# Ending the load of a graph network in another order: last streamed parts together, weights prepared in two places

**Profiler page.** One profiled execution on the slowest core, in us unless ns is written; L12 is line 12 of the kernel. 1 busy time (PEld: TensorE's weight loads), 2 busy tenths in 40 slices (PEclk: granted clock), 3 DMA queues, 4 the chain that ended last, 5 costly groups with the idle time before them and its releaser, 6 DMA issues.

```text
span 955.5 us, 11832 instructions
## 1 busy us (share of the span) xinstructions
PE 919.7 (96%) x4678; PEld 462.8 (48%) x4678; DVE 507.6 (53%) x1065; ACT 312.6 (33%) x420; POOL 140.9 (15%) x175
## 2 busy tenths in 40 slices
PE   3899999989989999999999999999999999999997
PEld 1455545544444454554545454554545454554544
DVE  4554444446899767585746347273646441222315
ACT  5776677732544213130212214141313310100101
POOL 2112222123232101010111022122100000000000
PEclk9899999999999999999999999999999999999999
DMA  9999999965764775644363276465554385465521
GB/s 370 384 371 375 384 349 404 372 191 214 293 221 166 276 307 189 238 169 176 110 242 111 88 309 219 166 228 203 191 206 154 129 356 198 176 220 180 165 96 45
DMA packets 65655, 220.71 MB, mean 231 GB/s; under 512 B 4416, under 2 KB 43072, under 8 KB 44096
## 3 DMA queue, kind: packets, MB, share of 16 engines
q1 hardware_dynamic: 56480, 182.73, 52.5%
q0 software_dynamic: 5312, 33.56, 8.9%
q10 hardware_dynamic: 3808, 3.67, 1.2%
HBM read 163.32 MB, written 56.62 MB: 230 GB/s over the span
## 4 chain that ended last, share of the span: by engine, by line
PE 68%; DMA 17%; DVE 6%; ACT 5%; issue 2%; SPq 1%; POOL 1%; ACTq 0%; DVEq 0%
PE bank L835 57%; DMA arena<-in_adj 15%; PE bank L785 6%; ACT field L919 4%; PE bank L678 3%; DMA x_between_layers<-arena 1%; DVE arena L1245 1%; DVE stats L1067 1%; PE bank L852 1%; DVE arena L1261 1%; DMA field<-s_slabs 1%; ACT arena L968 1%; DVE field L1293 0%; DMA arena<-in_x 0%; DVE arena L1314 0%
## 5 line engine op out<-in xcount | busy, mean ns | idle before, releaser
L835 PE MATMUL bank<-field 128*128 128x512 fp8e4 x2688 | 586.1, 379 | 1.1 <-DVE field L1297 0.6
L835 PEld LDWEIGHTS bank<-field 128*128 128x128 f16 x2688 | 262.8, 98 | 312.1 <-DVE field L1297 1.1
L678 PE MATMUL bank<-field 128*128 128x512 fp8e4 x1024 | 232.7, 385 | 1.1 <-DVE field L1114 1.1
L678 PEld LDWEIGHTS bank<-field 128*128 128x128 f16 x1024 | 101.5, 99 | 117.9 <-issue 6.8
L919 ACT ACTIVATE field<-arena,tiny 128x2048 fp8e4<-128x2048 f32 x64 | 128.1, 2001 | 51.9 <-DMA arena<-in_adj 51.7
L1344 DVE TENSOR_TENSOR arena<-bank,arena 128x512 f32<-128x512 f32 x48 | 33.0, 690 | 185.7 <-PE bank L835 125.6
L1010 ACT ACTIVATE arena<-arena,pooled_unit 128x512 f16<-128x512 f32 x47 | 32.6, 718 | 175.2 <-DVE arena L1344 113.5
L1002 ACT COPY arena<-bank 128x512 f32<-128x512 f32 x36 | 20.5, 586 | 207.3 <-PE bank L835 207.3
L968 ACT ACTIVATE arena<-arena,ln_bias,ln_scale 128x256 f32<-128x256 f32 x96 | 49.8, 589 | 68.6 <-DVE ln_bias L1273 68.6
L1349 DVE SCALAR_TENSOR_TENSOR arena<-arena,pooled_unit 128x512 f16<-128x512 f32 x47 | 34.2, 750 | 63.1 <-ACT arena L1010 63.1
L785 PE MATMUL bank<-slots,arena 128*128 128x256 f16 x576 | 67.0, 273 | 0.7 <-DVE arena L1451 0.7
(11 more groups left out here) (113 smaller groups left out, 531.0 us busy)
## 6 DMA issues: line engine op xcount, KB each, us to landing
arena<-in_adj SPq DMA_DIRECT2D x64, 1024.0 KB, 7.1
field<-s_slabs SPq DMA_DIRECT2D x60, 1024.0 KB, 5.0
s_slabs<-field POOLq DMA_DIRECT2D x24, 1024.0 KB, 4.9
x_between_layers<-arena SPq DMA_DIRECT2D x24, 512.0 KB, 3.3
arena<-x_between_layers SPq DMA_DIRECT2D x24, 512.0 KB, 5.0
arena<-in_x SPq DMA_DIRECT2D x8, 512.0 KB, 4.5
s_slabs<-field SPq DMA_DIRECT2D x4, 1024.0 KB, 6.4
raw_blocks<-field SPq DMA_DIRECT2D x4, 1024.0 KB, 8.9
```

The source lines that it names most:

```text
L678: done = nc.tensor.matmul(bank_[:, :], g[:, j, s, c * P:(c + 1) * P], columns(ch, j), start=(first and s == 0), stop=(last and s == 1))
L835: done = nc.tensor.matmul(bank[BANK_OF[k]][:, :], t_at(layer, b)[:, T_PLACE[k], q, h, :], rhs[:, CHUNKS[layer - 1][b] * CT + q, :], start= ...
```

**Timings so far.**

| | us |
|---|---|
| median of 3 runs | 955.91 (955.30 to 958.52) |
| profiled execution, its time | 957.34 |
| profiled execution, its span | 955.5 |
| TensorE matmul busy | 919.7 (96% of the span) |
| VectorE busy | 507.6 (53%) |
| ScalarE busy | 312.6 (33%) |

**Task.**

```python
deg = maximum((adj != 0).sum(-1), 1.0)
h = maximum(layernorm(x), 0); x = x + leaky_relu(An0 @ concat(h[:2048] @ Wr, h[2048:] @ Wd) + b0)
h = maximum(layernorm(x), 0); x = x + ((dis[:, None] * adj * dis) @ h) @ W1.T + b1
h = maximum(layernorm(x), 0); x = x + tanh((An2 @ h) @ W2.T + b2)
h = maximum(layernorm(x), 0); x = x + relu((An3 @ h + h) @ W3 + b3)
# An0, An2, An3: adj + I, scaled by roots of degrees on both sides
```

**Patch.**

- TensorE does the streamed parts of the last two tiles one behind the other, then turns the largest values (L723), then does the last burst of partial sums, and turns chunk 0's result (`untranspose(0)`) before L725 rather than within chunk 3.
- VectorE no longer takes the last partial sum first: it makes the degree scales, reduces the weights and makes the small diagonal before it.
- The weights' load waits for one converted transfer less, and goes to a place 1,024 words further on, with the third weight behind the stores of partial sums.
- The parts of the projection weights are not made there. The weights are loaded a second time into `w_again`, in layer 0's third chunk pair; ScalarE makes the high parts and VectorE the scales and the low parts in the first step of layer 1. The scales that need only the degrees' roots are made behind the first `scale`.
- One temporary area of the fourth pair (`passing`) moves to make room.

```diff
--- before.py
+++ after.py
@@ -156,7 +156,7 @@
 
         def passing(b):
 
-            first = (b + 1) * T_BYTES if b < NC else 4 * REGION + 2 * T_BYTES
+            first = (b + 1) * T_BYTES if b < NC - 1 else 4 * REGION + 2 * T_BYTES
             return field[:, first:first + CT * C * 4].bitcast(F32)
 
         def t_pair(b):
@@ -164,6 +164,9 @@
 
         def t_one(b):
             return passing(b)[:, 0:CHUNK].rearrange("p (q m) -> p q m", q=CT)
+
+
+        w_again = field[:, SPARE:SPARE + 3 * KT * C * 4].bitcast(F32).rearrange("p (l k n) -> p l k n", l=3, k=KT)
 
         arena = sb("arena", [P, 4 * (N // 2)], F32)
         stage = arena[:, 0:STAGES * (N // 2)].rearrange("p (s n) -> p s n", s=STAGES)
@@ -183,7 +186,7 @@
         update = part(4 * CW, CW).rearrange("p (t c) -> p t c", t=CT)
         g_low = part(5 * CW, CW).rearrange("p (t c) -> p t c", t=CT)
         g_top = part(6 * CW, CW).rearrange("p (t c) -> p t c", t=CT)
-        w_raw = part(4 * CW, 3 * KT * C).rearrange("p (l k n) -> p l k n", l=3, k=KT)
+        w_raw = part(5 * CW, 3 * KT * C).rearrange("p (l k n) -> p l k n", l=3, k=KT)
         partial_out = part(6 * CW, CW).rearrange("p (b n) -> p b n", b=2)
         partial_in = part(7 * CW, CW).rearrange("p (k n) -> p k n", k=KT)
         w_in_raw = part(7 * CW, 2 * KT * C).rearrange("p (w k n) -> p w k n", w=2, k=KT)
@@ -300,7 +303,10 @@
         maxes_diag_made = sem("maxes_diag_made")
         maxes_made = sem("maxes_made")
         pooled_unit_made = sem("pooled_unit_made")
+        w_unit_made = sem("w_unit_made")
+        w_proj_high = sem("w_proj_high")
         w_proj_made = sem("w_proj_made")
+        proj_in_again = sem("proj_in_again")
         acc_done = sem("acc_done")
         tiny_made = sem("tiny_made")
         dinv_made = sem("dinv_made")
@@ -391,8 +397,10 @@
                 if k == 2:
                     sp.dma_start(x_pairs[:, 1], x_in_pairs[1]).then_inc(x_pair_in[1], 16)
 
-            sp.wait_ge(a8_made, 2 * T)
+            sp.wait_ge(a8_made, 2 * T - 1)
             for k, w in enumerate((w3, w2t, w1t)):
+                if k == 2:
+                    sp.wait_ge(partial_stored[0], 16 * ((len(stored) + 1) // 2))
                 sp.dma_start(w_raw[:, k], w.rearrange("(k p) n -> p k n", p=P)).then_inc(proj_in, 16)
             for b in range(2):
                 sp.dma_start(x[:, b], rows_of(x_in, b)).then_inc(x_in_sb[b], 16)
@@ -429,6 +437,7 @@
                 layer, c, k = product_named(28 + m)
                 if m == 0:
                     sp.wait_ge(t_lo, 6 * NC)
+                    sp.wait_ge(w_proj_made, 1)
                 elif m < SLOTS:
                     left = (3, 1, 5, 6)[m - 1]
                     sp.wait_ge(product_done, product_at(1, NC - 1, left) + 1)
@@ -461,6 +470,10 @@
                         load_x(0, i + 1, s)
                     if i == 0 and s == 0:
                         spill_raw(1)
+                    if i == 2 and s == 0:
+                        has_been_stored(sp, 4, 1)
+                        for k, w in enumerate((w3, w2t, w1t)):
+                            sp.dma_start(w_again[:, k], w.rearrange("(k p) n -> p k n", p=P)).then_inc(proj_in_again, 16)
             store_x(0, NC - 1, 1)
             for layer in range(1, 4):
                 for i in range(NC):
@@ -679,6 +692,13 @@
                                             start=(first and s == 0), stop=(last and s == 1))
                 return done
 
+            def stream(j):
+                pe.wait_ge(diag_added, j + 1)
+                for ch in range(STREAMED):
+                    for c in range(KT):
+                        last = pool_half(acc(ch)[c], ch, c, j, j == 0, j == T - 1)
+                last.then_inc(streamed, 1)
+
             def partial_burst(behind, steps):
                 for u, j in steps:
                     ch, c, first, n = UNITS[u]
@@ -706,23 +726,21 @@
                         transpose_h(i + 1)
                 for b in range(2):
                     j = 2 * i + b
+                    if j == T - 1:
+                        break
                     if i == 0:
                         pe.wait_ge(g0_made, weighed(j))
                         if b == 1:
                             transpose_h(1)
-                    pe.wait_ge(diag_added, j + 1)
-                    for ch in range(STREAMED):
-                        for c in range(KT):
-                            last = pool_half(acc(ch)[c], ch, c, j, j == 0, j == T - 1)
-                    last.then_inc(streamed, 1)
+                    stream(j)
+                    if j == T - 2:
+                        stream(T - 1)
+                        pe.wait_ge(maxes_part_made, 2)
+                        nc.tensor.transpose(input_bank[0:4, 0:P], maxes_part[:, :], ident[:, :]).then_inc(maxes_turned, 1)
                     partial_burst(j, bursts[j])
                     if b == (i == 0) and i + 1 < T // 2:
                         input_product(i + 1)
-                    if j == T - 2:
-                        pe.wait_ge(maxes_part_made, 2)
-                        nc.tensor.transpose(input_bank[0:4, 0:P], maxes_part[:, :], ident[:, :]).then_inc(maxes_turned, 1)
-            pe.wait_ge(maxes_diag_made, 1)
-            nc.tensor.matmul(maxes_all[:, :], power[0:4, :], maxes_diag[0:4, :], start=True, stop=True).then_inc(maxes_made, 1)
+            partial_burst(T - 1, bursts[T - 1])
 
             def untranspose(ch):
                 if ch < STREAMED:
@@ -739,7 +757,10 @@
                                                    pooledT[:, ch % 2, k, q * P:(q + 1) * P], ident[:, :])
                 done.then_inc(y_done, 1)
 
-            untransposed_behind = {(3, 12): 0, (3, 20): 1, (3, 30): 2}
+            untranspose(0)
+            pe.wait_ge(maxes_diag_made, 1)
+            nc.tensor.matmul(maxes_all[:, :], power[0:4, :], maxes_diag[0:4, :], start=True, stop=True).then_inc(maxes_made, 1)
+            untransposed_behind = {(3, 20): 1, (3, 30): 2}
             for ch in range(STREAMED + 1, NCH):
                 first = min(first_left.get((ch, c), 0) for c in range(KT))
                 untransposed_behind[ch, min(first + (14 if ch == 5 else 10), T - 1)] = ch - 1
@@ -771,6 +792,8 @@
 
             def project(layer, i, s):
                 n = NCH * (layer - 1) + 2 * i + s
+                if n == 0:
+                    pe.wait_ge(w_proj_made, 1)
                 pe.wait_ge(pooled_lo, 2 * n + 2)
                 pe.wait_ge(y_read, NCH + n)
                 if layer == 3 and s == 0:
@@ -853,7 +876,6 @@
                                                    diag_parts[:, i, half, q, k * P:(k + 1) * P], ident[:, :])
                 done.then_inc(diag_turned, 1)
 
-            pe.wait_ge(w_proj_made, 1)
             for layer in range(1, 4):
                 for i in range(NC):
                     left = ORDER
@@ -1040,6 +1062,13 @@
                     t_high_both(b)
                 copy_sum(g_, 4)
                 copy_sum(g_, 3)
+                if g_ == 0:
+                    act.wait_ge(proj_in_again, 16 * 3)
+                    act.wait_ge(w_unit_made, 1)
+                    act.wait_ge(partial_copied, len(UNITS))
+                    for l in range(3):
+                        nc.scalar.activation(w_proj[:, l, 0], w_again[:, l], ACT.Copy, scale=w_unit[:, 1, l:l + 1]) \
+                            .then_inc(w_proj_high, 1)
                 copy_sum(g_, 1)
                 high(g_, 0, 1, sum_12, 5)
                 high(g_, 0, 0, sum_11, 6)
@@ -1162,10 +1191,6 @@
                 weigh(2 * i + 1, 1 if i == 0 else 2)
                 for u in ended_in[2 * i - 1] if i > 0 else []:
                     take_partial(u)
-            for j in (T - 2, T - 1):
-                for u in ended_in[j]:
-                    take_partial(u)
-
             def conv(i, k):
 
                 a11, a12, a21, a22 = [at.bitcast(I32) for at in blocks_at(i)]
@@ -1195,10 +1220,6 @@
             V.tensor_scalar(deg[:, :], deg1[:, :], -1.0, 1.0, ALU.add, ALU.max).then_inc(deg_made, 1)
             dve.wait_ge(deg_made, 1)
             V.tensor_reduce(maxes_part[:, 3:4], deg[:, :], AX.X, ALU.max).then_inc(maxes_part_made, 1)
-            dve.wait_ge(proj_in, 16 * 3)
-            V.tensor_reduce(maxes_part[:, 0:3], w_raw.rearrange("p l k n -> p l (k n)"), AX.X, ALU.max,
-                            apply_absolute_value=True).then_inc(maxes_part_made, 1)
-
             V.tensor_scalar(out_scale[:, 0, 0:H], dinv1[:, 0:H], wmax[:, 0:1], 1.0 / CODE, ALU.mult, ALU.mult)
             V.tensor_scalar(out_scale[:, 0, H:T], dinv1[:, H:T], wmax[:, 0:1], -1.0 / CODE, ALU.mult, ALU.mult)
             UNSCALE = 1.0 / (CODE * G_SCALE)
@@ -1208,29 +1229,40 @@
             V.tensor_scalar(g_scale[:, 2, :], dinv1[:, :], G_SCALE, None, ALU.mult)
             V.memset(g_scale[:, 3, :], G_SCALE)
             V.tensor_scalar(diag_scale[:, :], deg[:, :], 1.0, CODE, ALU.add, ALU.mult)
+            dve.wait_ge(proj_in, 16 * 3)
```

(42 more changed lines are left out.)

**Forecast.** The prediction took TensorE to set the pace where the adjacency load ends. Its terms, 2.8 + 1.8 + 0.9 - 0.5 = 5.0 us earlier, led to 951.0 us, range 949.3 to 953.6.

**Effect.** New time over old: 0.9956, so close to no change.

| | kernel before | changed kernel |
|---|---|---|
| median of 20 runs each, us | 958.15 (952.38 to 962.69) | 953.78 (949.22 to 958.84) |
| ratio to before, 95% interval | | 0.9956 (0.9941 to 0.9972) |
| profiled execution: time, span, us | 957.34, 955.5 | 956.27, 954.5 |
| TensorE matmul busy in the span, us | 919.7 | 918.9 |

The change makes the kernel 0.44% faster (0.28% to 0.59%), which is 4.2 us of 958.15 (2.7 to 5.7); the two medians differ by 4.4 us. That is close to the forecast gain of 4.9 us, yet the time lies 0.2 us above the range given: the kernel before, timed 20 times, is 2.2 us slower than the three runs of it that the forecast started from.

What follows compares the result with a forecast made beforehand.

Steps and rivals of the forecast that it cites:

- the mechanism: Where the adjacency load ends and layer 0's pooling starts, TensorE loses time in three places; the next chunk comes 5.0 us earlier.
- The wait and the copies: At the load's end: 2.82 us idle for VectorE's reduction and 0.92 us for ScalarE's copy go; about 0.5 us after L725 is new.
- The slow matmuls: The last streamed part's 12 matmuls, slow behind the idle time, take 4.37 us; at full clock about 2.6 us, gaining 1.8 us.
- The base: The time of the kernel before from which the forecast gain was subtracted: 955.91 us, median of three runs.
- The weights' making is worth nothing: Moving VectorE's weights' making, 220.4 to 225.1 us, gains nothing more: VectorE idles 3.20 us ahead of its first L1314.
- the strongest rival: The gain comes from taking the weights' making out of VectorE's way; made in the old place, ratio 0.999 to 1.001.
- Nothing was given back later: From layer 1 on TensorE is all but full, so the 5 us shift should reach the end.
- The feared way to the other side: Unshifted transfers, or the second weight load and crowded first step, give back nearly all 5 us: 955.5 us; same 0.10.

**Why the mechanism was right, one of its terms too large, and its base too low.**

**The main cause of the gain.** Before, VectorE reduced the weights only after it had copied the last partial sum, though it had stood idle for 6.71 us ahead of that copy, and TensorE, with nothing else in its order, stood idle for 2.82 us until the reduction was there. VectorE's timeline before:

```profile
211.04 0.69 DVE L1137 COPY arena<-bank 128x512 f32<-128x512 f32 x1 [6.71 <-PE bank L678]
...
211.96 1.74 DVE L1199 TENSOR_REDUCE maxes_part<-arena 128x3 f32<-128x1536 f32 x1
```

The change puts the reduction ahead of the copy. With the rest of the change kept and only TensorE's order put back, the wait is still gone, and the kernel takes 0.9949 (0.9927 to 0.9971) of the time before; with VectorE's order and the start of the weights' load put back too, the wait of 2.82 us returns and the ratio is 1.000 (0.998 to 1.002). The whole change takes 0.9956 (0.9941 to 0.9972).

**The wait and the copies, forecast as 2.8 + 0.9 - 0.5 = 3.2 us: right.** Where the clock does not fall, the stretch from the start of tile 30's streamed part to chunk 3's first matmul is 13.18 us with the wait and 9.84 us with the change, 3.34 us less. The wait for ScalarE's copy is gone and a wait of 0.60 us for `pooled_unit` has come, as forecast. Of this, 0.35 us is owed to TensorE's new order: with the old one the stretch is 10.19 us.

**The slow matmuls, forecast as another 1.8 us in every execution: too large.** In the one profile that the forecast had, 12 matmuls behind the wait took 4.37 us. The granted clock was 0.60 over 214.00 to 218.20 us, so for part of it the clock was at its lower level of 1.2 GHz; over 211.00 to 214.00, most of it the idle time, it was 1.00. At the full clock the 12 take 2.75 us and not the 2.6 of the forecast, so even there the term was 14.81 - 13.18 = 1.6 us. And it does not come every time: in four profiles of kernels with that same wait the 12 matmuls took 4.37, 4.16, 2.75 and 2.75 us. In the four profiles of kernels without it they took 2.75 us each time; two of four against none of four is little to go by. The mean granted clock of the timed executions shows the link better: 0.9927 over 47 executions of two kernels with the wait, 0.9940 over 56 of four kernels without it, a difference of 0.00135 with a standard error of 0.0003. For the kernel before against the change it is 0.0013 of 958 us, or 1.2 us. An estimate of the whole gain from these numbers is 3.3 + 1.2 = 4.5 us, where 4.2 us (2.7 to 5.7) was measured and 5.0 was the forecast sum.

That 1.2 us is not shown as time saved at this place. In the two executions where the clock did not fall behind the wait, it was low for longer behind TensorE's next long wait in layer 0: 54 matmuls there took 13.63 and 13.74 us, against 12.62 and 12.79 us where it had fallen. So from tile 30's streamed part to layer 1's first matmul the four profiles with the wait agree: 91.77, 91.32, 91.81 and 91.72 us. The change takes 87.28 us there, with the weights made in the old place 87.86, with TensorE's old order 86.89, which is 4.3 us less in the mean. Of it 3.3 us is what the shorter stretch gives at the full clock, nearly all of it idle time; what the rest is stays open. With the wait filled by unneeded matmuls the clock stayed up behind it, but this stretch took 91.36 us and the kernel 0.9986 (0.9965 to 1.0007) of the time before, no gain that the runs can show.

The Trainium skill (TensorE: Matmul & The Clock Gate, Part 1) says of the start of a kernel that the number of slow matmuls varies between runs of one and the same kernel. These traces show the like in the middle of one: 2.75, 4.16 and 4.37 us for the same 12 matmuls. One profile of a stretch with a fallen clock is one draw of several, and the forecast took it for the rule.

**The base: the step with the largest share of the miss.** The forecast subtracted its 4.9 us from 955.91 us, the median of three runs. Twenty runs of the same kernel have a median of 958.15 and reach from 952.38 to 962.69. Of the miss of 2.8 us against 951.0, 2.2 us is the base and 0.5 us the gain (958.15 - 953.78 = 4.4 us instead of 4.9), about the excess of the slow matmuls' term, 1.8 us against an average of 1.2. Either error alone would have left the time within the range of 949.3 to 953.6: the true base with the forecast gain gives 953.2, the forecast base with the measured gain 951.5. Together they gave 953.78. The spread comes at least in part from the load: over eight profiles of six kernels, tile 30's streamed part begins between 202.5 and 208.9 us (202.95 to 205.81 in the three of the kernel before), and everything from layer 1's first matmul to the end takes 657.9 to 658.3 us in all eight. Two kernels with the same gain show it at its widest: the one with the weights made in the old place has a span of 948.3 us and the change 954.5, 6.2 us more, and the start of tile 30's part differs by 6.4 us. ScalarE's idle time for adjacency transfers was 46.1 us in the one and 56.0 us in the other:

```profile
L937 ACT ACTIVATE field<-arena,tiny 128x2048 fp8e4<-128x2048 f32 x64 | 128.0, 2001 | 46.1 <-DMA arena<-in_adj 46.1
```

```profile
L941 ACT ACTIVATE field<-arena,tiny 128x2048 fp8e4<-128x2048 f32 x64 | 128.1, 2002 | 56.0 <-DMA arena<-in_adj 56.0
```

**The weights' making is worth nothing: right, and the strongest rival fell.** The change takes the making, 4.4 us of VectorE's time right behind the load and the largest block of work that it moves, out of there, and no time came of it. With the weights made in the old place and all else as changed, the ratio is 0.9943 (0.9922 to 0.9964), the full gain; with only the weights moved it is 1.000 (0.998 to 1.002). VectorE then waits for TensorE's chunk 3 either way, 3.67 us with the making in its way and 8.11 us without.

**Nothing was given back later: right.** The feared way to the other side was that the stores of x, a second load of the weights and a fuller first step of layer 1 would eat the gain. From chunk 3's first matmul to layer 1's first it takes 76.96, 77.22 and 78.14 us in three profiles of the kernel before, and 78.18 in the one with the wait filled; with the weights moved it takes 77.44 in the change, 76.70 with TensorE's old order and 78.54 with nothing but the move, and 78.03 with the weights made in the old place. The means, 77.6 us with the weights moved and 77.7 without, show nothing given back, within a spread of over 1 us between executions of one kernel. TensorE's later wait for VectorE was 4.25, 4.42 and 4.47 us before and is 4.69 us in the change (4.24 to 4.71 over all eight profiles). In layer 1's first step the parts of the weights fit into idle time, and the sum behind them waits only for its own product's copy. The changed kernel's timeline there:

```profile
323.23 1.95 ACT L1070 ACTIVATE slots<-field,w_unit 128x512 f16<-128x512 f32 x3
...
330.70 2.07 DVE L1262 SCALAR_TENSOR_TENSOR slots<-field,w_unit,slots 128x512 f16<-128x512 f32 x3
...
333.11 0.59 ACT L1024 COPY arena<-bank 128x512 f32<-128x512 f32 x1 [7.93 <-PE bank L858]
333.78 0.69 DVE L1378 TENSOR_TENSOR arena<-bank,arena 128x512 f32<-128x512 f32 x1 [1.01 <-DVE slots L1262]
```

The row names L1262 as the releaser of L1378, but the low parts were over at 332.77 and ScalarE's copy (L1024) ended at 333.70, just ahead of the sum: it is the copy that set it, as before.

**What to carry to other kernels.**

When an engine that sets the pace waits for a small result, look first at what the other engine does ahead of it in its own queue: here one reduction ahead of one copy gave most of the gain, while 4.4 us of work taken off an engine that then waits anyway gave none. Count the cost of a wait in two parts, the idle time, which here repeated to the hundredth, and the slower clock behind it, which came in some executions only. Read that second part over a stretch long enough to hold the next wait too: here what one place kept, the next one lost. A forecast in absolute time needs a base as good as its range: three runs that spread over 3 us don't carry a range of 4 us, when 20 runs spread over 10.

**What the runs showed of the hardware that was not expected.**

- The same wait of 2.82 us, four times, was followed by 12 matmuls in 4.37, 4.16, 2.75 and 2.75 us, with granted clocks between 0.60 and 1.00 in the stretches behind it.
- A longer wait shows the same spread: TensorE idles 4.24 to 4.71 us later in layer 0 in all eight profiles, and the 54 matmuls behind it took from 12.3 to 13.9 us.
- The two are linked: with the 2.82 us wait in the kernel, the 54 matmuls took 12.62 and 12.79 us where the clock had fallen behind that wait, and 13.63 and 13.74 us where it had not, so the sum over both places was 91.3 to 91.8 us in all four profiles. Why is open.
- The load of 64 MB varies by some 6 us between executions (start of tile 30's part 202.5 to 208.9 us over eight profiles of six kernels that load alike), more than the effect that was to be measured, while the 658 us behind layer 1's start vary by 0.4 us.
